# Time mix of an RWKV block: decays in one PSUM bank, key times value on GpSimd, mixers ahead of projections

**Profile.** One profiled execution on the slowest core, in us unless ns is written; L12 is line 12 of the kernel. 1 busy time (PEld: TensorE's weight loads), 2 busy tenths in 40 slices (PEclk: granted clock), 3 DMA queues, 4 the chain that ended last, 5 costly groups with the idle time before them and its releaser, 6 DMA issues. The chain is left out here.

```text
span 2352.5 us, 35049 instructions
## 1 busy us (share of the span) xinstructions
PE 2042.9 (87%) x12416; PEld 1675.7 (71%) x12416; DVE 1746.5 (74%) x2801; ACT 960.9 (41%) x2241; POOL 223.5 (10%) x118
## 2 busy tenths in 40 slices
PE   6787989898988965797899999689899985999999
PEld 4575767666675753686778788477777764899987
DVE  2799899999999893764677777477777765766665
ACT  1203122221313121442677777477676764222231
POOL 0000000000000000000100000010110001322231
PEclk9898989899999987899899999889999997999999
DMA  5334344443434341322210010131111015000000
GB/s 165 98 94 96 90 106 102 96 103 92 106 84 110 87 107 48 108 96 86 83 37 28 27 37 28 66 114 46 52 42 43 33 37 178 19 18 34 20 18 19
DMA packets 66895, 167.71 MB, mean 71 GB/s; under 512 B 9024, under 2 KB 24512, under 8 KB 57792
## 3 DMA queue, kind: packets, MB, share of 16 engines
q1 hardware_dynamic: 62400, 157.60, 24.1%
q10 hardware_dynamic: 4352, 8.39, 0.9%
HBM read 140.80 MB, written 25.17 MB: 71 GB/s over the span
## 5 line engine op out<-in xcount | busy, mean ns | idle before, releaser
L770 PE MATMUL tm_ps<-tm_unit,tm_pick 128*128 128x256 f32 x1024 | 285.3, 441 | 106.8 <-DVE tm_unit L479 106.7
L770 PEld LDWEIGHTS tm_ps<-tm_unit,tm_pick 128*128 128x128 f32 x1024 | 227.3, 226 | 162.3 <-DVE tm_unit L479 119.2
L473 DVE TENSOR_TENSOR_SCAN tm_unit<-tm_wide,tm_unit 128x2048 f32<-128x2048 f32 x64 | 282.5, 4414 | 0.3
L1537 ACT ACTIVATE ca_prob<-ca_low,ca_low_min 128x256 f32<-128x256 f32 x256 | 127.0, 498 | 93.7 <-DVE ca_low_min L1343 93.7
L1537 ACT ACTIVATE sa_prob<-sa_low,sa_low_min 128x256 f32<-128x256 f32 x256 | 127.0, 498 | 80.7 <-DVE sa_low_min L1343 78.2
L201 PE MATMUL ff_ps_hid<-ff_lnT_hi,ff_w_hi 128*128 128x256 f32 x512 | 146.0, 285 | 6.7 <-issue 4.4
L1335 DVE TENSOR_TENSOR sa_low<-sa_ps_score,sa_mask_neg 128x512 f32<-128x512 f32 x128 | 82.4, 685 | 92.5 <-PE sa_ps_score L1665 92.2
L479 DVE TENSOR_TENSOR tm_unit<-tm_unit,tm_rT 128x2048 f32<-128x2048 f32 x64 | 146.0, 2281 | 0.0
L203 PE MATMUL ff_ps_hid<-ff_lnT_hi,ff_w_lo 128*128 128x256 f32 x512 | 145.6, 284 | 0.0
L202 PE MATMUL ff_ps_hid<-ff_lnT_lo,ff_w_hi 128*128 128x256 f32 x512 | 145.5, 284 | 0.0
L464 DVE TENSOR_TENSOR tm_unit<-tm_unit,tm_kT 128x2040 f32<-128x2040 f32 x64 | 145.5, 2273 | 0.0
(11 more groups left out here) (299 smaller groups left out, 5390.1 us busy)
## 6 DMA issues: line engine op xcount, KB each, us to landing
tm_unit<-v_rows SPq DMA_DIRECT2D x64, 1024.0 KB
ff_stage<-in_w SPq DMA_DIRECT2D x16, 512.0 KB, 4.5
tm_x<-in_x SPq DMA_DIRECT2D x8, 512.0 KB, 12.8
v_rows<-tm_vT SPq DMA_DIRECT2D x8, 512.0 KB, 2.9
tm_res<-in_x SPq DMA_DIRECT2D x8, 512.0 KB, 3.8
x_stage<-tm_res ACTq DMA_DIRECT2D x8, 512.0 KB, 2.7
cm_x<-x_stage SPq DMA_DIRECT2D x8, 512.0 KB
cm_res<-x_stage SPq DMA_DIRECT2D x8, 512.0 KB
```

What stands on the lines that cost most here:

```text
L473: dve.tensor_tensor_scan(buf, wide[c % 2][:, :], buf, 0.0, ALU.mult, ALU.add).then_inc(scanned.sem, 1)
L770: r = pe.matmul(ps_y[:, c, :], pick[:, h * UW + s, :], unit[u % RING][:, s, :], start=False, stop=h == 1 and s == UW - 1)
L1537: r = act.activation(prob[h % LIVE][:, t, :], low[h % LIVE][:, t, :], ACT.Exp, bias=low_min[h % LIVE][:, t:t + 1], scale=-1.0, accum_out=r ...
```

**Old kernel.**

| | before |
|---|---|
| time, median of 3 runs | 2357.88 us |
| profiled execution, its time and its span | 2354.34 us, 2352.5 us |
| granted TensorE clock over the span | 0.933 |
| busy share of the span: TensorE matmul, VectorE, ScalarE, GpSimd | 87%, 74%, 41%, 10% |
| 150 to 860 us (time mix): matmul, VectorE, ScalarE busy | 628.4, 654.8, 163.7 us of 710 |
| output product (L798), 32 matmul records in 300 to 600 us | mean 599 ns |
| MLP, GpSimd product of 128x1024 (L1979) | mean 2425 ns |

**Computes.**

```python
xa = _ln(x, ln1_w, ln1_b)
sx = concatenate([state[:, i0 + 1][:, None], xa[:, :-1]], axis=1) - xa
t = tanh((xa + sx * maa_x) @ maa_w1).reshape(B, L, 5, -1)
m = einsum('blfd,fdc->blfc', t, maa_w2)          # mw, mk, mv, mr, mg
xk = xa + sx * (maa_k + mk)                      # xw, xv, xr, xg alike
w = exp(-exp(time_decay + tanh(xw @ decay_w1) @ decay_w2))
r, k, v = xr @ Wr.T, xk @ Wk.T, xv @ Wv.T        # 32 heads of 16
g = silu(xg @ Wg.T)
def step(s, inp):                                # 256 steps
    k_l, v_l, w_l, r_l = inp
    a = k_l[..., :, None] * v_l[..., None, :]
    out = einsum('bhs,bhst->bht', r_l, faaaa * a + s)
    return a + w_l[..., None] * s, out
y = group_norm(outs) * gn_w + gn_b
x = x + y * g @ Wo.T
```

**Modification.**

- The decay tile moves from two SBUF tiles of 8 copies to one PSUM bank of 2 copies; a scan of 2048 becomes four of 512. To make room, `ps_turn` shrinks to one bank of two slots, so that transposes, the `now` product and the spread of the group norm's inverse deviation go in two parts.
- The product with k and the copy of the first state move to GpSimd, one unit ahead of the scan.
- The LayerNorm's inverse root becomes a square root on ScalarE and a reciprocal on VectorE.
- Mixers stand ahead of projections on TensorE, one unit earlier relative to their use; on VectorE mixing, shifts, group norm, gate and residual stand between the scan and the read-out of a unit. `now` has a tile of its own.

Cut to its core (lines outside this cut are the two-part forms of LayerNorm, `now`, `spread_rstd` and `norm_apply`):

```diff
-        wide = [sb(f"wide{i}", [P, UW * L]) for i in range(2)]
-        now = rkf
+        now = sb("now", [P, CT, L])
-        bank = [... for i in range(4)]
-        ps_turn, ps_mix, ps_proj, ps_y = bank
+        bank = [... for i in range(3)]
+        ps_mix, ps_proj, ps_y = bank
+        ps_turn = ctx.enter_context(nc.psum_tensor("tm_ps_turn", [P, 2, L], F32))
+        wide = ctx.enter_context(nc.psum_tensor("tm_wide", [P, 2, L], F32))
...
+    def scalar_std(self, act, n):
+        act.wait_ge(self.var_done.sem, self.var_done.all(n))
+        act.activation(self.rstd[:, :], self.var[:, :], ACT.Sqrt).then_inc(self.std_done.sem, 1)
+    def vector_rstd(self, dve, n):
+        dve.wait_ge(self.std_done.sem, self.std_done.all(n))
+        dve.reciprocal(self.rstd[:, :], self.rstd[:, :]).then_inc(self.rstd_done.sem, 1)
...
             def unit_scan(n, u):
                 c = u // 2
-                buf = unit[u % RING][:, :, :].rearrange("p s l -> p (s l)")
+                buf = unit[u % RING][:, :, :].rearrange("p (i s) l -> p i (s l)", s=2)
+                decays = wide[:, :, :].rearrange("p s l -> p (s l)")
                 dve.wait_ge(kv_done.sem, kv_done.at(n, u + 1))
+                dve.wait_ge(s0_used.sem, s0_used.at(n, u + 1))
                 dve.wait_ge(wide_done.sem, wide_done.at(n, c + 1))
-                dve.tensor_tensor_scan(buf, wide[c % 2][:, :], buf, 0.0, ALU.mult, ALU.add).then_inc(scanned.sem, 1)
+                for i in range(UW // 2):
+                    r = dve.tensor_tensor_scan(buf[:, i, :], decays, buf[:, i, :], 0.0, ALU.mult, ALU.add)
+                r.then_inc(scanned.sem, 1)
...
             def step(n, par, prev_batch, next_batch):          # VectorE
                 for u in range(UNITS):
                     if next_batch:
                         if u == 0:
                             ln.vector_moments(dve, n + 1, 1 - par)
-                        if u >= 3:
-                            mix(n + 1, u - 3)
                         if u == 7:
-                            rkf_part(n + 1, 1 - par)
-                    if prev_batch:
-                        if u == 5:
-                            norm_apply(n - 1)
-                        if u == 6:
-                            gate(n - 1, 1 - par)
+                            now_part(n + 1, 0)
                     unit_scan(n, u)
                     if next_batch:
-                        if u >= 3:
-                            add(n + 1, u - 3)
                         if u == 0:
+                            ln.vector_rstd(dve, n + 1)
                             ln.vector_normalise(dve, n + 1, 1 - par)
-                    if u + 1 < UNITS:
-                        unit_kv(n, par, u + 1)
-                    elif next_batch:
-                        unit_kv(n + 1, 1 - par, 0)
-                    unit_read(n, par, u)
-                    if next_batch:
                         if u == 1:
                             shifts(n + 1, 1 - par)
+                        if 2 <= u < 7:
+                            mix(n + 1, u - 2)
+                            add(n + 1, u - 2)
+                        if u == 6:
+                            rkf_part(n + 1, 1 - par)
                         if u == 7:
-                            now_part(n + 1, 1 - par)
+                            now_part(n + 1, 1)
                     if u == 2:
                         silu(n, par)
-                    if prev_batch and u == 3:
-                        norm_rstd(n - 1)
-                    if prev_batch and u == 7:
-                        residual(n - 1)
+                    if prev_batch:
+                        if u == 3:
+                            norm_rstd(n - 1)
+                        if u == 4:
+                            norm_apply(n - 1, 0)
+                        if u == 5:
+                            norm_apply(n - 1, 1)
+                        if u == 6:
+                            gate(n - 1, 1 - par)
+                        if u == 7:
+                            residual(n - 1)
+                    unit_read(n, par, u)
...
         def _(pool):                                            # GpSimd
+            def unit_kv(n, par, u):
+                c, h = u // 2, u % 2
+                buf = unit[u % RING]
+                pool.wait_ge(unit_loaded[u % RING].sem, unit_loaded[u % RING].at(n, 16 * (u // RING + 1)))
+                if u == 0:
...
+                    pool.wait_ge(read_out.sem, read_out.at(n - 1, UNITS - 1))
+                else:
+                    pool.wait_ge(read_out.sem, read_out.at(n, u - 1))
+                pool.tensor_tensor(buf[:, :, 1:L], buf[:, :, 1:L],
+                                   kT[par][:, c, 1:L].unsqueeze(1).broadcast_to([P, UW, L - 1]), ALU.mult)\
+                    .then_inc(kv_done.sem, 1)
+                pool.tensor_copy(buf[:, :, 0:1], s0[par][:, c, h * UW:(h + 1) * UW].unsqueeze(2))\
+                    .then_inc(s0_used.sem, 1)
             def step(n, par, prev_batch, next_batch):
+                for u in range(1, UNITS):
+                    unit_kv(n, par, u)
                 if next_batch:
-                    ln.gpsimd_rstd(pool, n + 1)
+                    unit_kv(n + 1, 1 - par, 0)
...
             def widen(n, c):                                    # ScalarE
                 act.wait_ge(proj_out.sem, proj_out.at(n, 4))
-                if c < 2:
-                    act.wait_ge(scanned.sem, scanned.at(n - 1, 2 * c + 6))
-                else:
-                    act.wait_ge(scanned.sem, scanned.at(n, 2 * c - 2))
+                act.wait_ge(scanned.sem, scanned.at(n, 2 * c))
...
             def step(n, par, prev_batch, next_batch):           # TensorE
+                later = 2 if next_batch else 1
                 for u in range(UNITS):
                     if u == 0:
                         project(n, 4, "g")
-                    if u == 1:
-                        if next_batch:
-                            ln.tensor_turn(pe, n + 1)
-                    if u == 2:
-                        if prev_batch:
+                    if next_batch:
+                        if u == 1:
+                            for part in range(2):
+                                ln.tensor_turn(pe, n + 1, part)
+                        if u == 2:
+                            hidden(n + 1)
+                        if 2 <= u < 7:
+                            mixer(n + 1, u - 2)
+                    if prev_batch:
+                        if u == 2:
                             variance(n - 1, 1)
-                        if next_batch:
-                            hidden(n + 1)
-                            mixer(n + 1, 0)
-                    if u == 3 and next_batch:
-                        mixer(n + 1, 1)
-                    if u == 4 and prev_batch:
-                        spread_rstd(n - 1, 2 if next_batch else 1)
-                    if next_batch and u in (4, 5, 6):
-                        project(n + 1, u - 4, "vkr"[u - 4])
-                        mixer(n + 1, u - 2)
-                    if u == 7:
-                        if next_batch:
+                        if u in (4, 5):
+                            spread_rstd(n - 1, later, u - 4)
+                    if next_batch:
+                        if u in (3, 4, 5):
+                            project(n + 1, u - 3, "vkr"[u - 3])
+                        if u == 6:
                             decay_hidden(n + 1)
-                            now_part(n + 1)
                             decay_out(n + 1)
-                        if prev_batch:
-                            output(n - 1, 2 if next_batch else 1)
+                            now_part(n + 1, 0)
+                        if u == 7:
+                            now_part(n + 1, 1)
+                    if u == 7 and prev_batch:
+                        output(n - 1, later)
                     unit_part(n, u)
```

More of the change, by code:

```diff
@@ L99, in __init__ @@
     def __init__(self, ctx, nc, name, sem, x, x_loaded, turned, turned_free, out, out_free, scale, shift, ident, half,
-                 passed, parts=1):
+                 passed, parts=1, slots=CT):
         sb = lambda tile, shape: ctx.enter_context(nc.sbuf_tensor(f"{name}_ln_{tile}", shape, F32))
@@ L112, in __init__ @@
         self.var_done = sem("ln_var_done", 1)
+        self.std_done = sem("ln_std_done", 1)
         self.rstd_done = sem("ln_rstd_done", 1)
         self.normed_done = sem("ln_normed_done", 1)
-        self.parts = parts
+        self.parts, self.slots = parts, slots
         self.turned_done = sem("ln_turned_done", parts, 1)
@@ L162, in scalar_out @@
         for c in self.channels(part):
-            r = act.activation(self.out(c), self.turned[:, c, :], ACT.Identity,
+            r = act.activation(self.out(c), self.turned[:, c % self.slots, :], ACT.Identity,
                                bias=self.shift[:, c:c + 1], scale=self.scale[:, c:c + 1])
@@ L254, in time_mix @@
         y_sq = yg
```

(134 more changed lines are left out.)

49 lines of the change are left out of this document (17 added, 32 removed).

**Forecast.** VectorE limits, TensorE (92 us) close behind; the new order adds about 20 us idle, 112 us a batch against 101.3. Six batches +64, first +6, last -12, start -5: +53, rounded down to 2405 us, between 2325 and 2440.

**Outcome.** Run time went up by 2.7%.

The changed kernel takes 2425.28 us (median of 4 runs, 2420.08 to 2432.09) against 2361.24 us before (4 runs): ratio 1.0271, 95% interval [1.0236, 1.0307]. It is slower by 64 us. The profiled execution has a span of 2423.9 us.

What follows compares the result with a forecast made beforehand.

Steps and rivals of the forecast that it cites:

- the 19 us a batch: Eight products of keys and values, 2.27 us each, leave VectorE with the small copies; at most 9 us a batch can return.
- 92 us of work: TensorE's work in one batch at full clock: eight units, four projections, five mixers and about 24 us of smaller products.
- 6 us ahead of unit 1: TensorE idles about 6 us before unit 1, behind transposes in two parts, LayerNorm output, shifts and read-out.
- 5 ahead of unit 2: TensorE idles about 5 us before unit 2, behind hidden layer, tanh, mixer, mixing, addition, gate and read-out.
- 2.5 ahead of unit 6: TensorE idles 2.5 us before unit 6 in each batch.
- 3.5 ahead of unit 7: TensorE idles 3.5 us before unit 7: the read-out stands behind the residual, which waits for the 6.9 us output product.
- 101.3 us before: Time of one steady batch in the kernel before, taken as GpSimd's wait between two of its inverse roots.
- the first: The first batch of the time mix was to add about 6 us.
- the start: The start of the kernel was to give back about 5 us.
- The last batch: The last batch of the time mix, which only scans, was to give back some 12 us.
- small handovers: Some 3 us a batch of TensorE's idle time, beside its waits before units 1, 2, 6 and 7.
- the rounding down: The summed loss of +53 us was rounded down a little, to a forecast of 2405 us.

**Why the prediction was right.**

**Main cause.** The prediction expected 2405 us, between 2325 and 2440, because of VectorE's new order; 2425.3 us were measured. The change is slower because VectorE's mixing, shifts, gate and residual were put between a unit's scan and its read-out (the product with r), and TensorE can't sum a unit until it is read out. With the read-out alone moved back ahead of them the changed kernel took 2333.7 us instead of 2425.3, ratio 0.99 to the kernel before. The same order put alone into the kernel before made it 1.7% slower (2392.9 us). Both directions were measured; that the cost is 3.7% in the changed kernel and 1.7% in the one before means that about half of it comes only together with the rest of the change. In the profile the cause is TensorE's wait for the read-out, 72.2 us before, 102.3 after and 31.7 with the order undone, from 150 to 860 us of each. Over all its waits TensorE is idle 11.4, 20.3 and 10.2 us a batch.

**What VectorE gave away was worth little.** The prediction held that the 19 us a batch taken off VectorE (eight products of 2.27 us) could return at most 9, since TensorE has 92 us of work in a batch. In the new order nearly all of it became waiting: with the product back on VectorE the changed kernel took 2436.3 us, so the move to GpSimd is worth some 11 us there (15 by the ratios to the kernel before). VectorE's idle time ahead of the mixing, 119.6 us in this stretch, shrank to 47.4 us when it had the product to do.

**The walk through the queues.** The prediction followed one batch through the programs of both engines, with the durations of the trace before. It put 112 us on a batch of the changed kernel, 92 of TensorE's work and 20 of its idle time. The idle time came out right: 20.3 us a batch in the mean of six (11.4 before). Its single waits of TensorE were 6 us ahead of unit 1 (measured 6.37), 5 ahead of unit 2 (3.88, and 0.92 ahead of the mixer), 2.5 ahead of unit 6 (1.78 and two short ones) and 3.5 ahead of unit 7 (3.62). Against 101.3 us before this made a loss of 10.7 us a batch; from one start of the g projection to the next (it runs once a batch) it is 117.2 against 106.75, a loss of 10.5. Six batches gave +63 us for a forecast +64, the first +5.5 for +6, the start -3.1 for -5.

**Luck in the difference.** That 10.7 met 10.5 is luck: both levels were 5 us too low, each for a reason of its own. The 101.3 us before is the idle time of GpSimd between two inverse roots, without the 4.89 us of the root itself; a batch took 106.75. The 112 us after had every product at full clock. In fact some units are slower, most of them behind a wait: 5.41, 5.55 and 6.60 us instead of 3.72 after the change, 6.4 us a batch more than at full clock. The kernel before has such units too (5.41, 4.62 and 5.92 us, 4.8 us more), but they lie inside its measured time and needed no term. With the right 106.75 us before, the same sum gives +5.3 us a batch and about 2378 us: still slower and inside the range, but a third of the loss. The parts measured on both sides are 8.9 us of idle time and 1.6 us of slower matmuls. The granted clock of TensorE, 0.91 in the mean of 150 to 860 us against 0.93 before, shows these slower units as well; the two levels under this mean are 1.2 and 2.4 GHz.

**Steps that were wrong in size.** The last batch was to give back 12 us, and cost 0.3 (109.1 us from its g projection to the end of the time mix, 108.8 before). Three things stood against the saved products: GpSimd, one unit ahead, waits up to 6.2 us for the load of a unit; a read-out that begins beside GpSimd's product takes 3.98 us instead of 2.28; and the residual waits 7.89 us for the output product. They show in the timeline of the changed kernel:

```profile
914.82 3.81 POOL L577 TENSOR_TENSOR tm_unit<-tm_unit,tm_kT 128x2040 f32<-128x2040 f32 x1 [6.21 <-DMA tm_unit<-v_rows]
...
916.79 3.98 DVE L481 TENSOR_TENSOR tm_unit<-tm_unit,tm_rT 128x2048 f32<-128x2048 f32 x1
```

```profile
960.41 1.22 DVE L502 TENSOR_TENSOR tm_res<-tm_res,tm_ps 128x1024 f32<-128x1024 f32 x1 [7.89 <-PE tm_ps L826]
```

These three were read from the trace and not tried one by one. But with the read-out moved back ahead of the other work the last batch took 100.6 us, so the new order holds back some 8 of the 12 us here too.

**A wait that was missed.** The load of the next x stands in the queue behind three unit loads of 1 MB each, the last of which waits for the summing of unit 6. VectorE waits 5.25 us for it ahead of the moments, TensorE 2.52 us behind it ahead of unit 0, and the walk had no such wait. With this load alone moved ahead of the unit loads the changed kernel took 2403.2 us, some 21 us less; each of the six full batches is 2.9 us shorter. It isn't the main cause: the kernel remains 1.8% slower than the one before. That the idle time of a batch came out right without it is luck as well: the walk had some 3 us for small handovers without a name, and 3.9 were measured, 2.52 of which are this wait. Between the 2405 us forecast and the 2425 us measured lie the last batch (12 us), the start (2), the rounding down (6) and a kernel before whose median rose by 3 us with a fourth run, less some 3 us the other way.

**Not separated.** The shifts, silu, norm, gate and residual together carry the 1.6% that remain between mixing put back alone (2371.2 us, ratio 1.0063) and the whole order put back (0.99). Which of them carries how much wasn't run; in the trace with mixing alone put back most of TensorE's wait for the read-out stands ahead of unit 1, behind the shifts (6.38 us), and ahead of unit 7, behind the residual (3.61 us), and none ahead of units 2 to 6, where silu, norm and gate stand. TensorE's own new order, the two-part turns and the square root on ScalarE were not undone one by one; with all of them in place the kernel runs faster than before once VectorE's order is back, so together with the gain of the move to GpSimd they do not cost time, and what each is worth is open.

**What to carry to other kernels.**

Where two engines with fixed program orders hand tiles to each other, look for the instruction that the other engine waits for, and put nothing ahead of it that could as well stand behind it; least of all something that itself waits for the other engine. Work taken off the busiest engine returns no more than the distance to the next one (here 92 of 106.75 us), and the edit as a whole loses if it lengthens the hand-over. To price such an edit before it runs, walk one period through both queues with the durations of the trace, and walk the kernel before in the same way. Here only the changed kernel was walked and set against an interval read from the trace, and two errors of 5 us that have nothing to do with each other happened to cancel. The length of a period is the time from one start of an instruction to its next start, not its engine's idle time between.

**What the runs showed of the hardware.**

VectorE and GpSimd hold each other up, but not in every pair of operations. With the read-out put back ahead of the other work, where much of that work runs beside GpSimd's product of 128x2040 (inputs in SBUF), VectorE's addition of two SBUF tiles took 3.7 us in the mean instead of 1.22, and the shift 3.84 instead of 1.22, while the mixing with one input in PSUM stayed at 476 ns and the scans with their decays in PSUM at 1.20 us. The Trainium skill, page "SBUF — State Buffer", section "SBUF: two separate sides", says that a VectorE operation with two SBUF inputs and a GpSimd operation that reads SBUF share a port pair under an exclusive lock, and whichever starts first holds it for its whole instruction. By that rule the scans, whose decays now lie in PSUM, do not meet GpSimd's product, and the additions do; the trace agrees, with 1.20 us for a scan and 3.70 for an addition. That the decays in PSUM are what lets GpSimd run beside the scans follows from this rule; no run put them back into SBUF beside GpSimd's product. The old order of VectorE, which wins on hand-over, pays with this contention: with order and load of x put right, a batch still takes 103.3 us where TensorE has 92 us of work.

GpSimd itself was faster here than its rate in the MLP (2.43 us for 128x1024) would give: 3.81 us for 128x2040 in some units and 4.5 us in others, also with VectorE idle beside it (423.05 us, where VectorE waits for x, took 4.50); the trace doesn't show why. Its copy of 128x8 values took 0.20 us, and 1.2 to 2.3 us where a VectorE operation with two SBUF inputs was under way.
